# Expert rows in pages of 64 at fixed addresses, and LayerNorms by ln and exp

## The edit

The places are given out in pages of 64 rows, numbered through in the order in which the batches open them. After each batch the counts so far, rounded up to pages, tell which experts need new pages (`new`), and `page_end` is their running sum; a pick whose rank reaches past the pages that its expert already had goes to the new ones (`shift`), another to the last one opened (`opened`). So `x_dram` has 106 x 128 rows, and step j loads rows 128j to 128j+127 in one transfer. Filler is written to all 212 pages, in four transfers during attention, ahead of the first dispatch. The last weights are loaded without a wait for the fills. The LayerNorms take exp(-0.5 ln(var + eps)) on ScalarE, where they took a square root there and a reciprocal on VectorE, and one set of tables is loaded at the start.

```diff
 # SyncE
+            pages = x_dram.rearrange("(j p) c -> p j c", p=HALF)
+            def fill_pages(k):
+                n = HALVES // FILLS
+                sp.dma_start(pages[:, k * n:(k + 1) * n], fill[:, :].unsqueeze(1).to_broadcast([HALF, n, ROW])
+                             ).then_inc(S["filled"], 16)
             for p in range(PAIRS):
                 sp.wait_ge(S["score_mm"], p + 1)
...
+                if p % QUAD == QUAD - 1 and p > PAIRS // 2:
+                    fill_pages(p // QUAD - FILLS)
                 if p < late:
                     load_w(p)
-            sp.wait_ge(S["counts_known"], 1)
-            fill_rows(sp)
             sp.wait_ge(dispatched[1], 16 * sent(1))
...
-                if j % (AT_ONCE // 2) == 0:
-                    n = min(AT_ONCE, (EXPERT_TILES - j) * 2)
-                    first = numbers(sp, tile_base, j * 2, n, FILL * ROW_BYTES)
-                for x in range(2):
-                    row = first[j % (AT_ONCE // 2) * 2 + x]
-                    sp.dma_start(xg[x * HALF:(x + 1) * HALF, slot].bitcast(U8), rows_at(row)).then_inc(x_got[slot], 16)
+                sp.dma_start(xg[:, slot], x_dram[j * P:(j + 1) * P]).then_inc(x_got[slot], 16)
 # GpSimd, ahead of the first dispatch
+            pool.wait_ge(S["filled"], 16 * FILLS)
 # ScalarE
+            s.preload_act_table_set("natural_log_exp_and_others")
...
-                    s.activation(spread[:, 1 - r], bank[3][:, 0:GT], ACT.Sqrt, bias=eps[:, :]).then_inc(S["spread_done"], 1)
+                    s.activation(spread[:, 1 - r], bank[3][:, 0:GT], ACT.Ln, bias=eps[:, :]).then_inc(S["logged"], 1)
+                    act.wait_ge(S["logged"], i)
+                    s.activation(inv[:, 1 - r], spread[:, 1 - r], ACT.Exp, scale=-0.5).then_inc(S["inv_done"], 1)
...
-                        s.activation(sd2[:, (i - 1) % 2:(i - 1) % 2 + 1], moments[:, (i - 1) % 2, 1:2], ACT.Sqrt,
-                                     bias=eps[:, :]).then_inc(S["sd_done"], 1)
+                        s.activation(sd2[:, q], moments[:, (i - 1) % 2, 1:2], ACT.Ln, bias=eps[:, :]).then_inc(S["logged"], 1)
+                        act.wait_ge(S["logged"], GROUPS_OF_IMAGES + i)
+                        s.activation(rstd2[:, q], sd2[:, q], ACT.Exp, scale=-0.5).then_inc(S["rstd_done"], 1)
 # TensorE, each batch
+                t.matmul(bank[7][:, 0:EXPERTS], ones_b[:, :], carry[:, b % 2], start=True, stop=True).then_inc(S["totals_mm"], 1)
...
+                t.matmul(rank, less[:, :], limit[:, (b - 1) % 2].unsqueeze(1).to_broadcast([P, n, EXPERTS]),
                          start=False, stop=True).then_inc(S["rank_mm"], 1)
 # VectorE
-                    v.reciprocal(inv, spread[:, 1 - r]).then_inc(S["inv_done"], 1)
...
-                        v.reciprocal(rstd2[:, q:q + 1], sd2[:, q:q + 1]).then_inc(S["rstd_done"], 1)
...
+                dve.wait_ge(S["totals_mm"], b + 1)
+                link(v.tensor_scalar(rounded, bank[7][:, 0:EXPERTS], HALF / 2 - 0.5, ROUND, ALU.add, ALU.add))
+                v.tensor_scalar(limit[:, b % 2], rounded, ROUND, None, ALU.subtract)
+                link(v.scalar_tensor_tensor(out=new, in0=rounded, scalar=ROUND, in1=limit[:, (b - 1) % 2],
+                                            op0=ALU.subtract, op1=ALU.subtract))
+                link(v.tensor_tensor_scan(page_end[:, b], ones_f[:, :], new,
+                                          page_end[:, b - 1, EXPERTS - 1:EXPERTS] if b else 0.0, ALU.mult, ALU.add))
+                link(v.tensor_tensor(shift, page_end[:, b], new, ALU.subtract))
+                v.scalar_tensor_tensor(out=later, in0=new, scalar=0.0, in1=page_end[:, b], op0=ALU.is_gt, op1=ALU.mult)
+                link(v.tensor_tensor(shift, shift, opened[:, (b - 1) % 2], ALU.subtract))
+                v.tensor_tensor(opened[:, b % 2], opened[:, (b - 1) % 2], later, ALU.max)
...
+                link(v.scalar_tensor_tensor(out=sp_, in0=rank, scalar=0.0,
+                                            in1=shift.unsqueeze(1).to_broadcast([P, n, EXPERTS]), op0=ALU.is_ge, op1=ALU.mult))
+                link(v.tensor_tensor(sp_, sp_, rank, ALU.add))
+                link(v.tensor_tensor(sp_, sp_, opened[:, (b - 1) % 2].unsqueeze(1).to_broadcast([P, n, EXPERTS]), ALU.add))
```

More of the change, by code:

```diff
@@ L54 @@
 LATE = 8
-CAP = TILES * P
-FILL = EXPERTS * CAP
+FILLS = 4
+ROUND = float(1 << 29)
 PICKED = T * PICKS
@@ L61 @@
 AT_ONCE = 8
-ROW_BYTES = ROW * 4
 SPLITS = 3
@@ L96, in build @@
 def build(nc, patches, small, w_dram, b2_dram, out):
-    assert HALVES <= 2 * P and QUAD * 2 == GROUP and GROUPS_OF_IMAGES % 2 == 0
+    assert HALVES <= 2 * P and HALVES % FILLS == 0 and FILLS * QUAD * 2 == PAIRS and QUAD * 2 == GROUP and GROUPS_OF_IMAGES % 2 == 0
     assert len(BATCHES) == 4 and LARGEST * PICKS * ROW <= LATE * W_COLS and LATE * PAIRS % EXPERTS == 0
@@ L110, in build @@
         bias_dram = nc.dram_tensor("bias_dram", [IMAGES, SPLITS, HEADS, TOK], BF16, kind="Internal").ap()
-        x_dram = nc.dram_tensor("x_dram", [FILL + HALF, ROW], F32, kind="Internal").ap()
+        x_dram = nc.dram_tensor("x_dram", [SLOTS, ROW], F32, kind="Internal").ap()
         y_dram = nc.dram_tensor("y_dram", [PICKED, D], F32, kind="Internal").ap()
-        x_bytes = x_dram.bitcast(U8).rearrange("r c -> (r c)")
-        def rows_at(byte):
-            return x_bytes[ds(byte, HALF * ROW_BYTES)].rearrange("(p c) -> p c", c=ROW_BYTES)
         w = sb("w", [P, EXPERTS * W_COLS])
@@ L135, in build @@
         tile_no = sb("tile_no", [P, 2])
-        expert_no = sb("expert_no", [P, EXPERTS])
+        less = sb("less", [P, P], BF16)
         fill = sb("fill", [HALF, ROW])
@@ L171, in build @@
         spread = at([P, 2, GT])
-        inv = at([P, GT])
-        inv = at([P, GT])
+        inv = at([P, 2, GT])
         cb_f = at([HEADS, 2, GT])
@@ L204, in build @@
         tile_expert = at([1, 2 * P], I32)
-        tile_base = at([1, 2 * P], I32)
-        fill_base = at([1, EXPERTS], I32)
+        page_end = at([P, 3, EXPERTS])
         used_c = used[0]
@@ L234, in build @@
         den = at([P, 2, LARGEST * 2])
[L235 to L241, removed]
+        place = at([P, LARGEST, PICKS])
+        rounded = at([P, EXPERTS])
+        new = at([P, EXPERTS])
+        limit = at([P, 2, EXPERTS], BF16)
+        opened = at([P, 2, EXPERTS])
+        shift = at([P, EXPERTS])
+        later = at([P, EXPERTS])
+        spot = at([P, LARGEST, EXPERTS])
+        cmp = at([P, 2, 3, EXPERTS])
+        page_col = at([P, 2])
+        page_expert = at([1, 2 * P], I32)
         used[0] = used_c
@@ L266, in build @@
             identity_made consts_made pool_step cls_placed
-            embed_mm h_placed center_mm squared var_mm spread_done inv_done xn_done qk_mm q_done k_done
+            embed_mm h_placed center_mm squared var_mm logged inv_done xn_done qk_mm q_done k_done
             bias_scaled high_done high_left middle_done middle_left bias_split
@@ L270, in build @@
             probs_turned pT_done context_mm ctx_copied context_turned ctxT_done project_mm h_added pads_done
-            h_turned h_rowed stat_done moments_done sd_done rstd_done xn_rowed xn_turned xnT_done logit_mm logit_done
+            h_turned h_rowed stat_done moments_done rstd_done xn_rowed xn_turned xnT_done logit_mm logit_done
             route tables_made gap_ready exp_ready mask_ready rank_mm slots_ready dispatched_a dispatched_b ids_placed
-            totals_mm columns_ready columns_mm counts_known tiles_known filled spare_filled c_step c_ready
+            totals_mm columns_ready columns_mm tiles_known filled c_step c_ready
             x_turned x_ready hidden_mm relu_done last_relu y_mm y_done pair_added sum_added
@@ L325, in numbers @@
             return v
[L327 to L332, removed]
         def scatters_to(r):
@@ L375, in _ @@
             sp.wait_ge(S["consts_made"], 1)
-            sp.dma_start(x_dram[FILL:FILL + HALF], fill[:, :]).then_inc(S["spare_filled"], 16)
             for q in range(2):
@@ L407, in _ @@
                 load_w(p)
-            sp.wait_ge(S["tiles_known"], 1)
-            sp.wait_ge(S["spare_filled"], 16)
-            sp.wait_ge(S["filled"], 16 * EXPERTS)
             for b in (len(batches) - 2, len(batches) - 1):
                 sp.wait_ge(dispatched[b % 2], 16 * sent(b))
+            sp.wait_ge(S["tiles_known"], 1)
             for j in range(EXPERT_TILES):
@@ L482, in _ @@
             g.iota(iota8[:, :], pattern=[[1, NE]], base=0, channel_multiplier=0, allow_small_or_imprecise_dtypes=True)
-            g.iota(tile_no[:, :], pattern=[[P, 2]], base=0, channel_multiplier=1, allow_small_or_imprecise_dtypes=True)
-            g.iota(expert_no[:, :], pattern=[[1, EXPERTS]], base=0, channel_multiplier=0,
-                   allow_small_or_imprecise_dtypes=True)
+            g.iota(tile_no[:, :], pattern=[[P * HALF, 2]], base=0, channel_multiplier=HALF, allow_small_or_imprecise_dtypes=True)
+            g.memset(less[:, :], -1.0 / P)
```

(67 more changed lines are left out.)

## The program it belongs to

```python
h = patches @ w.T + b;  h = concat([cls_tok, h])          # (64, 37, 128)
h = h + attention(layernorm(h))                            # 8 heads, scores = q*mixing @ k + bias
xt = layernorm(h)
v1, i1 = top_k(xt @ g1, 2);  c1 = softmax(v1)              # 2 of 8 groups
v2, i2 = top_k(xt @ g2, 2);  c2 = softmax(v2)              # 2 of 8 experts in each
y = relu(xt @ W1[g, e] + b1[g, e]) @ W2[g, e] + b2[g, e]   # 128 -> 256 -> 128
h = h + sum over the 4 picks of c1 * c2 * y
```

## The kernel as it stood

| | us |
|---|---|
| median of 3 runs | 491.89 |
| profiled execution | 494.57, span 492.8 |
| busy: TensorE, VectorE, GpSimd, ScalarE | 330.2, 307.8, 263.6, 208.9 |
| share of the span on the chain that ended last: line 425 (SyncE, loads of rows) | 26% |
| the same, line 332 (SyncE, fills) | 7% |
| line 425: first and last issue | 284.5, 449.6 |
| line 558 (GpSimd, rows to `x_dram`): first and last | 178.1, 280.3 |

### Its profile

How to read it: one execution, slowest core, us unless ns; L and a number is a source line. 1 busy time by engine, 2 the same in 40 slices (tenths; PEclk the granted TensorE clock), 3 DMA queues, 4 the chain that set the end, 5 groups by cost and what they waited for, 6 DMA issues and landing times.

```text
span 492.8 us, 12274 instructions
## 1 busy us (share of the span) xinstructions
PE 330.2 (67%) x4129; PEld 232.7 (47%) x4129; DVE 307.8 (62%) x926; ACT 208.9 (42%) x758; POOL 263.6 (53%) x306
## 2 busy tenths in 40 slices
PE   3999789999985052260237739997979889898000
PEld 2666367777763031030014427775756667676000
DVE  0344456666654987869751128887878787786261
ACT  1344355555544152150013316665656566665000
POOL 5075774444400047477777606766566666675441
PEclk9999999999995555555555559999999999998655
DMA  8800019776600001011334352333333232321491
GB/s 321 315 5 4 3 27 371 214 214 204 188 1 0 0 24 54 32 49 49 88 96 102 89 205 62 85 88 77 80 86 77 73 83 77 81 67 30 146 306 42
DMA packets 41481, 50.72 MB, mean 103 GB/s; under 512 B 10797, under 2 KB 31186, under 8 KB 41424
## 3 DMA queue, kind: packets, MB, share of 16 engines
q1 hardware_dynamic: 35600, 40.19, 27.8%
q0 software_dynamic: 5824, 9.80, 6.2%
HBM read 36.67 MB, written 15.36 MB: 106 GB/s over the span
## 4 chain that ended last, share of the span: by engine, by line
SPq 38%; PE 30%; DVE 12%; issue 7%; DMA 4%; ACT 4%; POOL 3%; POOLq 0%; DVEq 0%; ACTq 0%
SPq L425 26%; SPq L332 7%; PE bank L720 5%; SPq L322 4%; DMA arena<-y_dram 3%; PE bank L768 3%; PE bank L820 3%; PE bank L776 3%; PE bank L790 3%; PE bank L804 3%; PE bank L798 2%; PE bank L782 1%; DVE arena L1018 1%; ACT arena L657 1%; DVE arena L1025 1%
## 5 line engine op out<-in xcount | busy, mean ns | idle before, releaser
L567 POOL DMA_INDIRECT y_dram<-arena x106 | 106.9, 1009 | 71.9 <-ACT arena L700 42.1
L690 ACT ACTIVATE arena<-bank,arena 128x64 f32<-128x64 f32 x318 | 76.8, 312 | 69.2 <-PE bank L878 67.2
L1143 DVE COPY arena<-w 128x514 f32 x212 | 88.5, 459 | 27.0 <-PE bank L890 16.2
L878 PE MATMUL bank<-arena 128*64 128x64 f32 x1696 | 74.2, 231 | 1.2 <-DVE arena L1147 1.1
L558 POOL DMA_INDIRECT x_dram<-arena x48 | 47.0, 980 | 42.7 <-DVE arena L1080 28.4
L878 PEld LDWEIGHTS bank<-arena 128*64 128x64 f32 x1696 | 59.4, 140 | 14.9 <-DVE arena L1147 2.1
L890 PE MATMUL bank<-arena 128*64 128x128 f32 x848 | 65.9, 277 | 0.3 <-ACT arena L690 0.3
L521 POOL TENSOR_TENSOR arena<-arena,wp 128x592 f32<-128x592 f32 x32 | 38.1, 1192 | 35.6 <-PE bank L782 35.5
L871 PE MATMUL bank<-ident,arena 128*128 128x128 f32 x106 | 35.4, 335 | 27.6 <-DMA arena<-x_dram 27.4
L890 PEld LDWEIGHTS bank<-arena 128*64 128x64 f32 x848 | 45.8, 140 | 0.6 <-ACT arena L690 0.6
L700 ACT ACTIVATE arena<-bank,arena 128x128 f32<-128x128 f32 x106 | 40.0, 377 | 1.3 <-PE bank L890 1.0
(11 more groups left out here) (172 smaller groups left out, 591.2 us busy)
## 6 DMA issues: line engine op xcount, KB each, us to landing
w<-w_in SPq DMA_DIRECT2D x32, 514.0 KB, 4.3
w<-patches_in SPq DMA_DIRECT2D x8, 864.0 KB, 5.3
arena<-x_dram SPq DMA_DIRECT2D x212, 32.5 KB
arena<-y_dram SPq DMA_DIRECT2D x18, 256.0 KB, 3.8
x_dram<-fill SPq DMA_DIRECT2D x65, 32.5 KB, 4.3
y_dram<-arena POOLq DMA_INDIRECT x106
out<-arena SPq DMA_DIRECT2D x18, 64.0 KB, 3.3
x_dram<-arena POOLq DMA_INDIRECT x48
```

Source lines behind the costliest of these rows:

```text
L567: g.indirect_dma_start(y_dram, bass.IndirectOffsetOnAxis(xg[:, slot, D:D + 1].bitcast(I32), 0), y_sb[:, slot], None, bounds_check=PICKED - ...
L690: last = s.activation(hidT[:, k % 2, half, x * HALF:(x + 1) * HALF], bank[2 + k % 2][:, col:col + HALF], ACT.Relu, bias=w_now[:, k % 3, x, ...
L878: last = t.matmul(out_[c * HALF:(c + 1) * HALF, col:col + HALF], w_now[:, k % 3, x, half * P + c * HALF:half * P + (c + 1) * HALF], xgT[:, ...
L1143: v.tensor_copy(w_now[:, j % 3, x], w[:, ds(e[x] * W_COLS, W_COLS)])
```

## A guess before measuring

The prediction took SyncE's issue of two loads a step to bound the expert stage: 492 - 19 (steps) - 3 (late weights), with routes and embedding cancelling, about 470 us, between 459 and 481; faster by over 1% 0.93.

## Timing with the edit

New time over old: 0.9614, so faster.

The changed kernel takes 472.11 us (median of 4 runs, 471.58 to 473.03); 4 runs of the kernel before have a median of 491.51 us. The ratio is 0.9614, with a 95% interval of 0.9564 to 0.9663. The profiled execution took 473.03 us, with a span of 471.3 us against 492.8 us. The profiled execution of the kernel before, 494.57 us, is longer than all its timed ones (487.72 to 492.35 us), so the spans differ by 21.5 us where the medians differ by 19.4 us.

The account below looks back on a forecast made before the run.

Parts of the forecast that it names:

- two issues of 0.68 us and the register reads: Expert stage, SyncE: two loads a step at 0.68 us each, more with register reads, end last; one load leaves about 0.7 us.
- 1.40 to 1.42 us: Expert stage: the forecast time of a step after the change, against 1.59 us before.
- about 19 us: Expert stage: the saving over 106 steps at 1.40 to 1.42 us a step instead of 1.59 us.
- Taking away the transposes' wait alone: Expert stage, TensorE: taking 12.7 of 80 us of idle time away gives about 1.35 us a step.
- VectorE's 1.48 us: Expert stage: two weight copies of 0.46 us plus about 0.56 us for two other operations, a near next limit per step.
- 3 us of gain: Ahead of the expert stage: about 3 us back, as late weights go early instead of just ahead of the first loads.
- 6 us of loss in the routes: Routes: three wide operations and some small ones more, about 3 us for each of two batches that hold GpSimd up.
- The LayerNorm term: Embedding's chain, both ends: reciprocals of 2.01 us and a table load or two go, saving 3 to 4 us.
- The way to a slower kernel: Fill of about 7 MB delays first dispatch some 12 us, routes cost 9, VectorE keeps 1.5 us steps: near 500 us; slower 0.03.
- The fills: Ahead of the expert stage: 64 fills leave SyncE's path, small gain, since the last dispatch was issued only at 280.3 us.

## Review

### Why the prediction was right, and which terms were off

The forecast was 470 us (459 to 481), the measured time 472.11 us. The direction and the mechanism were right; two terms were off by about 3 us each in opposite directions, so that the forecast came within some 2 us of the measured time is in part luck.

- **The main cause: SyncE could not issue the loads of rows as fast as the expert steps could use them.** Before, each step took two loads of 64 rows at addresses read from a table, and the steps came every 1.554 us; after, one load of 128 rows at a fixed address, and they came every 1.336 us. Over 105 steps that is 22.9 us, against a difference of 21.5 us between the spans. With the old feed alone put back into the changed kernel it took 497.26 us, with 1.549 us a step: the whole gain was gone. In the kernel before, TensorE's transposes sat idle 12.7 us in 80 us for rows; in the changed kernel 0.0 us.
- **What in the feed was dear.** The prediction said two issues of 0.68 us and the register reads. Both counted, though its ten issues in 6.82 us hold one read of eight addresses already. With two loads of 64 rows at fixed addresses the kernel took 483.49 us: the table reads (27 of 0.526 us, 14.2 us) are about half of the gain. The other half is the shape, not the count: an issue of 64 rows took 0.597 us at a fixed address and 0.545 us at one from a register, in either case 0.64 us from one start to the next, an issue of 128 rows 0.320 us alone and 0.43 us back to back. With each step's 128 rows loaded twice the kernel took 473.96 us, and with them loaded in two halves of 65 columns 473.74 us. That a fixed address by itself makes an issue cheaper was expected for one run, and it was wrong. Nor is the usual issue alone the price: a tenth of the 64-row issues took 0.8 to 1.9 us, which brings a pair from 1.28 to the 1.43 us that the step took.
- The Trainium skill, "DMA: Bandwidth & Descriptors", section "Rules for kernel authors", advises against two transfers to disjoint partition halves and for one transfer of 128 partitions, since both halves spread over the same DMA engines. The runs agree with the advice (483.49 against 472.11 us), but the price that they show is SyncE's issue: the DMA engines were busy for 0.35 of the stretch from 350 to 430 us with the halves, and for 0.33 with whole loads.
- **The step after the change was forecast at 1.40 to 1.42 us, and was 1.38 by the same measure.** The forecast counted 106 steps from the first transpose to the last scatter, 1.59 us each; after the change that is 290.9 to 437.4 us. So the term "about 19 us" measured 22.0. (From transpose to transpose the step is 1.336 us.) Taking away the transposes' wait alone had given the forecast 1.35; what lifted it to 1.40 and more was VectorE's 1.48 us, added up from mean durations, and that step failed: these durations overlap. In the 80 us in which 61 steps fit VectorE was busy 72.56 us, 1.19 us a step, where the means add up to 1.47. The pace now looks like TensorE's, busy 79.62 of 80 us, an engine that the forecast did not name as the next limit; that is read from its busy time and from what did not move the step, for no run eased TensorE itself. GpSimd, which in these 80 us was busy 61.67 us and waited 18.5 us for its own issue, had no slack either, but does not set the pace: with every other scatter left out the steps still took 1.331 us, and the kernel 468.17 us, most of the difference lying behind the last step.
- **Ahead of the stage the forecast had 3 us of gain; the stage in fact began 0.4 us later.** By the forecast's own terms it was less than 3: it let 6 us of loss in the routes cancel 3 to 4 us of gain in the LayerNorms, which leaves 2 to 3 us of loss. Routes: about 3 us more for each of two batches was right; in the first batch the time from the end of the running count to the places grew from 5.7 to 8.7 us, and the last dispatch left 6.4 us later. With the late weights out of the way of the first rows, 6.1 us came back instead of 3: from the last dispatch to the first transpose it is 4.1 us, not 10.2. That the weights account for all of this was not tried by itself. The LayerNorm term failed: 3 to 4 us were expected from the removed reciprocals of 2.01 us and table loads, and attention's first multiplication moved by 1.0 us (62.16 to 61.13 us), the routing's first tile by 0.4 us. In the embedding TensorE had other work at the first reciprocal and its period of 5.70 us a group did not change; 0.36 us were gained by the start of that period and the rest in the last group.
- **The way to a slower kernel did not open.** The prediction's was that the filler holds up the first dispatch by some 12 us and VectorE keeps the steps at 1.5 us. The 7 MB of filler went out in four transfers of 15.8 us during attention, at whose end 0.8 us of the 1.0 us that the embedding had gained were gone; GpSimd had the filler at 163.2 us, and the first dispatch, which needs the places too, began at 180.7 us.
- **The fills were not worth the length of their run.** Their line held 7% of the old chain, and they kept SyncE busy from 236.8 to 281.6 us, 45 us. With 64 such transfers put back in that place the changed kernel took 474.38 us, about 2 us more, a difference that its interval does not tell from none: they run beside GpSimd's dispatch, whose last scatter is issued at 287.4 us there. The prediction had read this rightly. What the fills cost in the kernel before is not shown by this: there they held the last weights back until the dispatch was out, and so may have had a part in the 6.1 us above.

What of the 0.8 us in attention belongs to the filler was not tried, nor were the LayerNorms by themselves.

### What to carry to other kernels

When a queue's issue is the longest line of the chain and the consumer's idle time names the transfer, count that queue's time per step: address reads and short shapes are in it, and making addresses constant by laying out the data in the order of use takes them out. A share of the chain says where the time was spent, not what it is worth: a 41 us run of fills beside a longer dispatch was worth about 2 us, while TensorE's 27 us of waiting for rows went with a gain of 22.9 us in the expert stage. Estimate the next limit from busy time per step in a saturated stretch, not from a sum of mean durations, which overlap.

### What the runs showed of the hardware

- SyncE took longer to issue a transfer of 64 rows of 520 bytes (0.597 us) than one of 128 rows of 520 bytes (0.43 us back to back, 0.320 us alone) or of 128 rows of 260 bytes (0.43 us). Why is not shown. An address from a register did not make a 64-row issue dearer (0.545 us, and 0.64 us from one start to the next, as at a fixed address); reading eight of them from a table took 0.526 us. About one in ten of the 64-row issues took over 0.8 us (21 of 212 at fixed addresses), also unexplained.
- The one table load of ScalarE that is left took 1283 ns, as the Trainium skill has it ("ScalarE: Activation LUTs", section "What ACT_TABLE_LOAD costs"); ln and exp then ran from one set through the whole kernel.
